# Graph layer with a dense and a gathered path: 144 instead of 132 dense groups, two gathered groups per step, and own rows kept from the head

### What is the reference?

```python
h = relu(layernorm(x))
parts = [relu(h)]
for t in range(3):
    msg = relu(h[src] @ W_e[t].T + b_e[t])           # per edge
    msg = where(edge_type == t, msg, 0)
    parts.append(segment_sum(msg, dst, 6250))
agg = concatenate(parts, axis=1)                      # 6250 x 512
updated = select by node_type of (agg @ W_n[t].T + b_n[t])
out = x + updated + h
```

### What was edited?

12 groups go from the gathered path to the dense one: 24 batches, 72 rounds, 259 gathered groups. A step now holds two gathered groups with two PSUM areas, and 7 or so pieces of dense work. VectorE's order in a step is finish, dense additions, one-hots of the next step, dense sums, and last the additions of the gathered groups. The gather has 7 buffers for 6 and the dense one-hots 4 for 3; `key` and `iota_w` are fp16. In the head GpSimd adds h to x in place, and x+h and the transposed h are stored to DRAM; the finish loads both, and its normalisation, transpose, copy and addition are gone.

```diff
-BATCHES = 22
+BATCHES = 24
-SLOTS = 6
+SLOTS = 7
+GS = 2
-HOTS = 3
+HOTS = 4
...
-    D0, D1 = 1, NS - 4
+    NSS = -(-NS // GS)
+    D0, D1 = 0, NSS - 2
...
-        FIN.append(max(READY[i] + 1, FIN[-1] + 2 if FIN else 0))
+        FIN.append(max(READY[i] + 1, FIN[-1] + 1 if FIN else 0))
...
# sync, head, per block
+                sp.wait_ge(hT_ok, i + 1)
+                sp.dma_start(own_hT[i, :, :], hT[:, i % UN, :]).then_inc(hT_out[i % UN], 16)
+                if i + 1 in KEPT:
+                    a = KEPT[KEPT.index(i + 1) - 1]
+                    sp.wait_ge(xh_ok, i + 1)
+                    sp.dma_start(own_x[a * P:(i + 1) * P, :].rearrange("(b p) d -> p b d", p=P),
+                                 xb[:, a * D:(i + 1) * D].rearrange("p (b d) -> p b d", d=D)).then_inc(xh_out, 16)
# gpsimd, head
+            for i in range(NB):
+                pool.wait_ge(h_ok, i + 1)
+                pool.tensor_tensor(xb[:, blk(i)], xb[:, blk(i)], h[:, i % UN, :], ALU.add).then_inc(xh_ok, 1)
# scalar, head
             def norm(i):
+                if i >= UN:
+                    act.wait_ge(xh_ok, i - UN + 1)
# tensor
-                if s >= 1:
+                if s % GS == 0 and s:
                     pe.wait_ge(acc_add, ADD_S[s - 1])
...
-                for j in fin_at(s - 1):
-                    finish(j)
-                for j in fin_at(s):
-                    own_transpose(j)
-                for kind, i in pieces(s)[:1]:
+                for g in groups(s):
+                    gathered(g)
+                todo = pieces(s)
+                for kind, i in todo[:2]:
+                    piece(kind, i)
+                for j in fin_at(s):
+                    finish(j)
+                for kind, i in todo[2:]:
+                    piece(kind, i)
                 for q in turns_of(s):
                     turn_slots(q)
# vector
             for s in range(STEPS):
-                if s + 1 < NS:
-                    hot(s + 1)
-                if s < NS:
-                    add(s)
-                for j in fin_at(s):
-                    own(j)
                 for j in fin_at(s - 1):
                     finish(j)
-                for kind, i in pieces(s + 1):
-                    if kind == "build":
-                        dense_hot(i)
-                for m in splits_at(s):
-                    plane_rests(m)
+                for q in adds_of(s):
+                    dense_add(q)
+                for g in groups(s + 1):
+                    hot(g)
+                hots(s + 1)
                 for q in sums_of(s):
                     dense_sum(q)
-                for q in adds_of(s):
-                    dense_add(q)
+                for g in groups(s):
+                    add(g)
+                for m in splits_at(s):
+                    plane_rests(m)
```

More of the change, by code:

```diff
@@ L64, in build @@
     table = nc.dram_tensor("message_table", [N, TD], F32, kind="Internal").ap()
+    own_x = nc.dram_tensor("own_x", [NB * P, D], F32, kind="Internal").ap()
+    own_hT = nc.dram_tensor("own_hT", [NB, D, P], F32, kind="Internal").ap()
     table_rows = table.rearrange("n (t d) -> (n t) d", t=T)
-    D0, D1 = 1, NS - 4
+    NSS = -(-NS // GS)
+    D0, D1 = 0, NSS - 2
     DENSE = [("build", k) for k in range(BG)]
@@ L80, in pieces @@
         return DENSE[n * (s - D0) // m:n * (s - D0 + 1) // m]
-    PROD_STEP = {i: s for s in range(NS) for kind, i in pieces(s) if kind == "prod"}
+    PROD_STEP = {i: s for s in range(NSS) for kind, i in pieces(s) if kind == "prod"}
     LAST = [PROD_STEP[q * MC + MC - 1] for q in range(NQ)]
@@ L87, in done_in @@
         if g < GD:
-            return g
-        return LAST[NQ - BATCHES + (g - GD) // BG] + 3
+            return g // GS
+        return LAST[NQ - BATCHES + (g - GD) // BG] + 2
     READY = [max(done_in(g) for g in range(G) if SLOPE * g - SLACK <= (i + 1) * P - 1) for i in range(NB)]
@@ L99, in build @@
     for s in range(STEPS):
-        if s < NS:
+        for q in range(NQ):
+            if LAST[q] + 2 == s:
+                n += BG
+                ADD_D.append(n)
+        for g in range(s * GS, min(s * GS + GS, NS)):
             n += 1
             ADD_S.append(n)
[L103 to L106, removed]
         THROUGH.append(n)
@@ L112, in turns_of, with adds_of, groups @@
     def turns_of(s):
+        return [q for q in range(NQ) if LAST[q] + 1 == s]
+    def adds_of(s):
         return [q for q in range(NQ) if LAST[q] + 2 == s]
-    def adds_of(s):
-        return [q for q in range(NQ) if LAST[q] + 3 == s]
+    def groups(s):
+        return range(s * GS, min(s * GS + GS, NS))
     def fin_at(s):
@@ L122, in split_step @@
         t, c = divmod(m, MC)
-        return c // 2 if t == 0 else PROD_STEP[(t * BATCHES - 1) * MC + c] + 1
+        return c // 4 if t == 0 else PROD_STEP[(t * BATCHES - 1) * MC + c] + 1
     SPLIT = [split_step(m) for m in range(T * MC)]
@@ L165, in build @@
         onehot = sb("onehot", [P, 4, TPG, T * WS])
-        iota_w = sb("iota_w", [P, T * WS])
+        iota_w = sb("iota_w", [P, T * WS], F16)
         iota_c = sb("iota_c", [P, 1])
@@ L176, in build @@
         idx = sb("idx", [P, NS, TPG], I32)
-        key = sb("key", [P, GD, TPG])
+        key = sb("key", [P, GD, TPG], F16)
         jkey = sb("jkey", [P, ND, TPG])
@@ L211, in build @@
         st = [work[:, a * MC * D:(a + 1) * MC * D].rearrange("p (h d) -> p h d", h=MC) for a in range(2)]
-        h_own = work[:, 4 * TD + 4 * D:4 * TD + 6 * D].rearrange("p (s d) -> p s d", s=2)
-        hT_own = work[:, 4 * TD + 6 * D:4 * TD + 8 * D].rearrange("p (s d) -> p s d", s=2)
+        hT_own = work[:, 4 * TD + 4 * D:4 * TD + 8 * D].rearrange("p (s d) -> p s d", s=4)
+        fb_h_own = work[:, 0:D]
+        fb_hT_own = work[:, D:2 * D]
         xr = sb("xr", [P, 4, D])
@@ L279, in build @@
         o_st = [sem(f"o_st{i}") for i in range(4)]
[L280 to L283, removed]
+        xh_ok = sem("xh_ok")
+        xh_out = sem("xh_out")
+        hT_out = [sem(f"hT_out{i}") for i in range(UN)]
+        hT_ld = [sem(f"hT_ld{i}") for i in range(4)]
         fin_mm = sem("fin_mm")
@@ L317, in build @@
         CUTS = (0,) + CHUNKS + (NB,)
+        KEPT = (0, 13, 26, 38, NB)
         def blk(i):
@@ L358, in _ @@
                 sp.dma_start(table[i * P:i * P + n, :], msg[0:n, i % UN, :]).then_inc(tab_out[i % UN], 16)
+                sp.wait_ge(hT_ok, i + 1)
[5 more added lines that the diff above has]
+                                 xb[:, a * D:(i + 1) * D].rearrange("p (b d) -> p b d", d=D)).then_inc(xh_out, 16)
+            for s in range(UN):
+                sp.wait_ge(hT_out[s], 16 * len(range(s, NB, UN)))
+            sp.wait_ge(xh_out, 16 * (len(KEPT) - 1))
             for s in range(UN):
@@ L380, in load_x @@
                 n = min(P, N - i * P)
-                sp.dma_start(xr[0:n, j % 4, :], x[i * P:i * P + n, :]).then_inc(x_ld[j % 4], 16)
+                sp.dma_start(xr[0:n, j % 4, :], own_x[i * P:i * P + n, :]).then_inc(x_ld[j % 4], 16)
+                sp.dma_start(hT_own[:, j % 4, :], own_hT[i, :, :]).then_inc(hT_ld[j % 4], 16)
             def store(j):
@@ L530, in gathered @@
                 pe.wait_ge(hot_ok, s + 1)
-                if s >= 1:
+                if s % GS == 0 and s:
                     pe.wait_ge(acc_add, ADD_S[s - 1])
-                to = psS[:, 0:T * WG].rearrange("p (t w) -> p t w", t=T)
+                to = psS[:, s % GS * T * WG:(s % GS + 1) * T * WG].rearrange("p (t w) -> p t w", t=T)
                 for u in range(TPG):
@@ L571, in turn_slots, with finish @@
                              ident[0:BG * WG, 0:BG * WG]).then_inc(d_turn, 1)
-            def own_transpose(j):
-                pe.wait_ge(own_h, j + 1)
+            def finish(j):
+                i = ORDER[j]
+                pe.wait_ge(hT_ld[j % 4], 16 * (j // 4 + 1))
                 if j >= 1:
                     pe.wait_ge(fin_ok, j)
[L577 to L581, removed]
                 pe.wait_ge(acc_add, THROUGH[READY[i]])
                 pe.matmul(psF[:, 0:TD], ones[:, :], bn_3[:, :], start=True, stop=False)
-                pe.matmul(psF[:, 0:TD], hT_own[:, j % 2, :], wnT[:, 0, :], start=False, stop=False)
+                pe.matmul(psF[:, 0:TD], hT_own[:, j % 4, :], wnT[:, 0, :], start=False, stop=False)
                 for t in range(T):
@@ L591, in _, with piece @@
             pe.wait_ge(ctl_ok, 1)
-            for s in range(STEPS):
-                if s < NS:
-                    gathered(s)
-                for j in fin_at(s - 1):
-                    finish(j)
-                for j in fin_at(s):
-                    own_transpose(j)
-                for kind, i in pieces(s)[:1]:
-                    if kind == "build":
-                        count(i)
-                    else:
-                        product(i)
+            pe.wait_ge(turn_a, SETS.count("A"))
+            pe.wait_ge(turn_d, SETS.count("D"))
+            def piece(kind, i):
+                if kind == "build":
```

(65 more changed lines are left out.)

### Where does the old version spend its time?

The page is one execution under the profiler, slowest core; times in us unless marked ns, Lnnn a source line. Parts: engine busy times, 40 slices in busy tenths (PEclk is TensorE's granted clock), DMA queues, the critical chain, the costliest instruction groups (busy, mean ns, idle before and its releaser), DMA issues.

```text
span 1698.1 us, 27313 instructions
## 1 busy us (share of the span) xinstructions
PE 1467.3 (86%) x9388; PEld 1154.7 (68%) x9388; DVE 1014.3 (60%) x3408; ACT 555.2 (33%) x1093; POOL 1141.3 (67%) x1100
## 2 busy tenths in 40 slices
PE   6867998889988969988899888789888898998776
PEld 2346877667877758877777777578777777776333
DVE  4678766655656676766666566667666666663211
ACT  6545333222323343333323233433332333231010
POOL 0057777777777777777777777777777777776000
PEclk9967999999999979999999999979999999999777
DMA  6333111111111231111111112221111111111000
GB/s 223 128 98 88 54 53 53 52 52 54 53 51 53 63 110 56 54 54 52 54 52 55 52 54 76 83 68 54 52 54 52 49 54 54 54 55 54 16 20 16
DMA packets 79701, 105.18 MB, mean 62 GB/s; under 512 B 20278, under 2 KB 59349, under 8 KB 79563
## 3 DMA queue, kind: packets, MB, share of 16 engines
q0 software_dynamic: 34688, 71.11, 14.7%
q1 hardware_dynamic: 43997, 31.29, 5.9%
q10 hardware_dynamic: 878, 1.02, 0.2%
HBM read 90.53 MB, written 12.80 MB: 61 GB/s over the span
## 4 chain that ended last, share of the span: by engine, by line
POOL 48%; PE 25%; issue 16%; DVE 7%; ACT 2%; DMA 2%; DVEq 0%; ACTq 0%; POOLq 0%; SPq 0%
POOL rows L431 48%; PE ps L563 6%; PE ps L586 5%; PE ps L549 4%; PE ps L535 3%; PE ps L482 2%; PE ps L584 2%; DVE xr L1032 1%; DMA rows<-message_table,idx 1%; DVE arena L993 1%; DVE work L1017 1%; ACT mem L731 1%; DVE lhot L995 1%; DVE mem L1019 1%; PE ps L480 1%
## 5 line engine op out<-in xcount | busy, mean ns | idle before, releaser
L431 POOL DMA_INDIRECT rows<-message_table,idx x1084 | 1137.5, 1049 | 425.2 <-issue 326.7
L720 ACT CAST arena<-ps 128x500 f16<-128x500 f32 x792 | 418.6, 579 | 860.3 <-PE ps L549 846.2
L563 PE MATMUL ps<-mem,arena 128*120 128x384 bf16 x3234 | 631.7, 340 | 0.5 <-DVE acc L977 0.5
L563 PEld LDWEIGHTS ps<-mem,arena 128*120 128x120 f16 x3234 | 438.9, 141 | 89.2 <-issue 4.5
L993 DVE TENSOR_SCALAR arena<-iota_j,jkey 128x400 bf16<-128x400 f16 (+2 forms) x1584 | 435.7, 336 | 0.2 <-issue 0.2
L549 PE MATMUL ps<-arena,lhot 128*128 128x200 bf16 (+1 forms) x3168 | 406.8, 281 | 11.5 <-ACT arena L720 10.5
L535 PE MATMUL ps<-onehot,rows 128*128 128x27 f32 x2168 | 288.1, 274 | 147.9 <-DMA rows<-message_table,idx 122.7
L535 PEld LDWEIGHTS ps<-onehot,rows 128*128 128x128 f32 x2168 | 277.9, 198 | 193.5 <-DMA rows<-message_table,idx 164.8
L977 DVE TENSOR_TENSOR acc<-ps,acc 128x20 f32 (+1 forms) x667 | 129.5, 194 | 411.4 <-PE ps L535 359.7
L549 PEld LDWEIGHTS ps<-arena,lhot 128*128 128x128 bf16 x3168 | 325.4, 109 | 53.7 <-issue 17.8
L995 DVE TENSOR_TENSOR lhot<-iota_l,lkey 128x512 bf16<-128x512 f16 x396 | 268.6, 678 | 0.0
(11 more groups left out here) (106 smaller groups left out, 412.5 us busy)
## 6 DMA issues: line engine op xcount, KB each, us to landing
rows<-message_table,idx POOLq DMA_INDIRECT x1084
message_table<-work SPq DMA_DIRECT2D x48, 192.0 KB, 1.8
work<-message_table SPq DMA_DIRECT2D x18, 448.0 KB
xr<-in_x_dram SPq DMA_DIRECT2D x48, 64.0 KB
out_dram<-xr SPq DMA_DIRECT2D x48, 64.0 KB
work<-message_table SPq DMA_DIRECT2D x3, 384.0 KB
arena<-in_L_gnn_W_n_dram ACTq DMA_DIRECT2D x1, 768.0 KB, 8.3
acc<-in_src_dram SPq DMA_DIRECT2D x3, 256.0 KB
```

Of the source, the lines that this page charges most:

```text
L431: pool.indirect_dma_start(out=rows[:, g % SLOTS, u, :], out_offset=None, in_=table_rows, in_offset=bass.IndirectOffsetOnAxis(ap=idx[:, g, ...
L563: m = pe.matmul(psQ[q % 2][0:BG * WG, 0:3 * D], counts[q % 2][:, c * MC + e, :], planes[:, c * MC + e, :, :].rearrange("p v d -> p (v d)") ...
L720: act.copy(counts[q % 2][:, half * HH:(half + 1) * HH, k * WG:(k + 1) * WG], psB[m % 4][:, 0:HH * WG].rearrange("p (h w) -> p h w", w=WG)) ...
```

### What were the times without the change?

| what | value |
|---|---|
| median of 3 runs | 1691.21 us (1683.6 to 1695.97) |
| profiled execution, its own time | 1700.05 us, span 1698.1 us |
| PE / DVE / ACT / POOL busy | 1467.3 / 1014.3 / 555.2 / 1141.3 us |
| chain that ended last, by engine | POOL 48%, PE 25%, issue 16%, DVE 7% |
| last gathered rows land | at 1568.6 us |
| finishes in the chain behind that | 18, most of them 6.84 us apart |

### What happened to the run time?

Change in run time: +2.6%.

The kernel became slower: 1736.81 us, median of 10 runs (1717.17 to 1750.91), against 1691.11 us, median of 10 runs of the kernel before (1671.68 to 1696.18). The ratio is 1.0262, 95% interval 1.0214 to 1.031; it leaves out two runs of the changed kernel (1748.47 and 1750.91 us) that fell in a slower state. The profiled execution took 1732.75 us, span 1731.0 us.

The account below looks back on a forecast made before the run. The prediction took GpSimd's indirect loads to bound the loop, with TensorE close behind. From 1691 us it took 42 for the loop, added 6 for the head and took 4 for the finishes: 1651 us, range 1620 to 1682.

Parts of the forecast that it names:

- What bounds the loop: Stretch from about 104 to 1566 us: GpSimd's indirect loads, 1.35 us each, bound it; TensorE close behind, about 89% busy.
- The step that failed: Loop: 48 fewer loads leave GpSimd 1398 us; with slower loads and TensorE's waits the stretch is 1420 us, 42 less.
- the price of one stall: Loop: VectorE's additions stand behind one-hots waiting for TensorE's builds, so steps with four builds can stall about 1 us.
- The way to a slower time: Loop: late additions stall TensorE a few us per step over 130 steps, about 1695 us; slower by over 1%: chance 0.04.
- The six rounds: Loop: six dense rounds add 96 us to TensorE, about 22 us comes back; from about 1293 to 1367 us, 98%.
- Slower loads beside a busier VectorE: Loop: 36 more sets of one-hots, about 64 us, keep VectorE busier and slow indirect loads, giving back perhaps 15 us.
- The head: Before the loop: two kinds of stores and a GpSimd addition per block make it 6 us longer.
- The finishes behind the loop: After the loop: each finish loses transpose and copy, 0.66 us, but 19 or 20 replace 18: about 4 us less.
- the step from 6.84 us: After the loop: a finish took 6.84 us before, of which transpose and copy, 0.66 us, were to go.

### Why was the prediction wrong?

**The main cause.** The changed kernel took 1737 us because VectorE's additions of the gathered sums stand last in each step, behind dense one-hots that wait for TensorE's builds, while the same change takes from TensorE the slack that could have hidden it. Moving those additions ahead of the one-hots, and nothing else, brought it to 1619.07 us (ratio to the kernel before 0.9629, where the changed kernel has 1.0262). The share by itself is no fault: the old kernel with 24 batches took 1630.41 us (0.9697). Late additions by themselves are none either: the changed kernel with 22 batches took 1640.08 us (0.9762), and its loads waited only 4.0 us for TensorE. It is the two together.

**What bounds the loop.** The prediction had GpSimd's loads as the bound of the loop, and TensorE close behind. That was right for the kernel before and for the changed kernel once its additions came first: 1036 loads and the issue between them are 1400 us of a loop of 1405 us, with TensorE close behind. In the changed kernel as it is, TensorE sets the loop, and GpSimd waits 122.9 us for it.

**The step that failed.** The prediction put the loop at 1420 us, which its terms make up as 1398 us for 1036 loads, 15 us for slower loads, and what is left, some 7 us, for the waits between TensorE and VectorE. The loop measured 1518 us, 61 us longer than before and not 42 us shorter, and GpSimd stood 122.9 us of it waiting for TensorE. TensorE's idle time implied by 1420 us was 53 us, and it was 142 us. The mechanism had been named (additions behind one-hots that wait for builds), and the price of one stall, about 1 us, was near: TensorE waited for the additions ahead of gathered products in 94 places, 0.82 us each. What failed is the sum: those stalls came to 76.7 us and lowered the clock as well, where some 7 us had been left for them. The way to a slower time was told (a few us of stall per step, the loop at its old length, 1695 us) and given a chance of 0.04; the 1737 us lie even beyond it. Another 28.9 us, in 7 places, that the profile puts down to additions ahead of dense products have another cause: they were the same with the additions first, and fell to 2.2 us once the planes of the table were made earlier in their step.

**A term that was missing: the clock.** TensorE's busy time was carried over as if it were work. It holds time at the half clock that follows waits. The same matmuls kept TensorE busy for 1374 us in the loop with late additions and 1310 us with early ones, at a granted clock of 0.93 and 0.95. So the late additions cost some 46 us of idle time and 64 us of slower matmuls, of which the clock records account for 48 us. The old kernel with 24 batches shows it the other way: 482 more matmuls in the loop at no more busy time, 1290.6 for 1290.9 us, with waits for gathered rows of 29.9 us in place of 122.7 us; the clock records account for 46 us of what it saved. The six rounds were to bring TensorE to 1367 us, 98% of the loop; in the two kernels with 24 batches in which its gathered products did not wait for late additions (the old one, and the changed one with the additions first) it was busy 1291 and 1310 us, 93% of the loop. That the changed kernel's 1376 us came near the forecast is luck: the stalls put in what the forecast had too much.

**Slower loads beside a busier VectorE.** 15 us were allowed for it. Loads took 1.049 us before, 1.031 after, and 1.053 with the additions first, where VectorE was busy 71% of the loop against 63% before. The last gives 4 us over 1036 loads; the term was too large and changed nothing.

**The head.** Forecast 6 us longer, measured 13 us (114 to 127 us). But the old head, unchanged, took 120 us in the old kernel with 24 batches, and the new one 122 to 127 us in the four kernels that have it. What the stores and additions in the head cost by themselves stays open, between 2 and 13 us.

**The finishes behind the loop.** A gain of 4 us was forecast, and 41 us came (38 us if the loop is ended ahead of the first finish). That 19 or 20 finishes would follow in place of 18 was right, there were 19. Losing transpose and copy was priced about right, at 0.66 us for each: in the old kernel with 24 batches, where these finishes in part run at full clock, they stand 5.14 us apart, and in the changed kernel 4.43 us, 0.71 us less. The rest of the step from 6.84 us, 1.70 us for each, is clock, and no term of the prediction held it. Rows of the old kernel with 24 batches, at either level:

```profile
1542.25 2.10 PE L586 MATMUL ps<-wnT,acc 128*128 128x384 f32 x6
1547.39 2.10 PE L586 MATMUL ps<-wnT,acc 128*128 128x384 f32 x6
...
1605.85 3.07 PE L586 MATMUL ps<-wnT,acc 128*128 128x384 f32 x6
1612.65 3.08 PE L586 MATMUL ps<-wnT,acc 128*128 128x384 f32 x6
```

The same six products take 2.10 or 3.07 us, the two ahead of them 0.91 or 1.65 us, and the finishes stand 5.14 or some 6.80 us apart. In the kernel before, the granted clock of this stretch was 0.74, in the changed one 0.98.

**What stays open.** One could let TensorE run a step ahead of the additions with more PSUM buffers. That wasn't tried, nor was it tried to vary the number of one-hot buffers.

### What carries over to other kernels?

VectorE worked through its queue in the order written (the operands of two additions were there at 805.80 us, and they ran at 816.47 us), so a short operation that another engine waits for must not stand behind one that waits for that engine: place it as soon as its operand is there, and price every loop in which the two queues wait for each other. Busy time of TensorE is not work: before adding it up for a new balance, ask how much of it ran at half clock behind waits, because these runs show that waits which vanish give that back, and waits which appear can cost twice, once idle and once in slower matmuls. When one change shifts the load and reorders a queue, judge each alone: here each alone came out faster than the kernel before, and the pair cost 7% against the same kernel with two lines moved.

### What was not expected of the hardware?

TensorE stood at the higher clock through nearly all finishes of the changed kernel, with waits of 1.33 us in each and 66% busy (57.03 of 86 us), and not in those of the kernel before, with 72% busy (91.84 of 127 us, stretched by the half clock) and a transpose between two waits. The other three kernels with the new finish had 0.98 to 1.00 there. In the old kernel with 24 batches the old finish ran at either clock, 0.84 in the mean. Which pattern of work decides that, no run isolates.
